# State-space stage of a fused perceiver layer: two convolution taps and the skip term as ScalarE products that VectorE adds, with another order of the lead-in

**Profile.** The page is one execution under the profiler, slowest core; times in us unless marked ns, Lnnn a source line. Parts: engine busy times, 40 slices in busy tenths (PEclk is TensorE's granted clock), DMA queues, the critical chain, the costliest instruction groups (busy, mean ns, idle before and its releaser), DMA issues. The chain is left out here.

```text
span 1562.4 us, 20783 instructions
## 1 busy us (share of the span) xinstructions
PE 1466.5 (94%) x8080; PEld 1100.3 (70%) x8080; DVE 714.6 (46%) x1454; ACT 380.8 (24%) x788; POOL 295.3 (19%) x408
## 2 busy tenths in 40 slices
PE   7889999999688899999999898999999999999998
PEld 3555565586576778787777577767787787878776
DVE  0234444449988868666865633731121212112124
ACT  1121111154645344343433111000111111111110
POOL 1011111113352333323241301240000000000003
PEclk9999999999798999999999899999999999999999
DMA  9542226400100021222123227855675857667535
GB/s 368 217 162 108 108 108 246 172 1 1 41 8 1 24 74 52 68 61 68 41 68 114 69 68 280 304 192 178 247 288 207 295 210 285 248 248 286 211 146 162
DMA packets 129837, 235.72 MB, mean 151 GB/s; under 512 B 8170, under 2 KB 40938, under 8 KB 125156
## 3 DMA queue, kind: packets, MB, share of 16 engines
q1 hardware_dynamic: 121796, 214.21, 38.5%
q0 software_dynamic: 4864, 15.21, 2.8%
q10 hardware_dynamic: 3104, 5.31, 0.9%
HBM read 217.34 MB, written 18.94 MB: 151 GB/s over the span
## 5 line engine op out<-in xcount | busy, mean ns | idle before, releaser
L2225 PEld LDWEIGHTS psC<-C_hTs,C_w 128*128 128x128 f32 x1536 | 209.3, 190 | 6.7 <-issue 6.7
L2225 PE MATMUL psC<-C_hTs,C_w 128*128 128x160 f32 x1536 | 212.1, 300 | 0.0
L2431 DVE TENSOR_TENSOR C_hTs<-C_sl,psC 128x160 f32<-128x160 f32 x128 | 41.1, 321 | 208.7 <-ACT C_sl L2301 208.7
L2233 PE MATMUL psC<-C_w,C_hTs 128*128 128x512 f32 x256 | 114.1, 598 | 0.9 <-DVE C_hTs L2431 0.8
L1081 PE MATMUL psAB<-arena,w_in_a 128*128 128x128 f32 x768 | 108.8, 278 | 5.0 <-ACT arena L1322 5.0
L2154 POOL DMA_INDIRECT C_gathered<-expert_rows,C_slot_i x16 | 16.7, 1046 | 477.5 <-DMA expert_rows<-C_gathered 472.9
L2301 ACT ACTIVATE C_sl<-psC 128x160 f32<-128x160 f32 x128 | 38.9, 304 | 266.0 <-PE psC L2225 193.3
L1081 PEld LDWEIGHTS psAB<-arena,w_in_a 128*128 128x128 f32 x768 | 97.7, 194 | 8.3 <-ACT arena L1402 5.1
L335 PEld LDWEIGHTS psAB<-arena 128*128 128x128 f32 x768 | 89.7, 195 | 15.4 <-ACT arena L512 8.9
L335 PE MATMUL psAB<-arena 128*128 128x128 f32 x768 | 93.7, 281 | 5.0 <-ACT arena L512 4.8
L2233 PEld LDWEIGHTS psC<-C_w,C_hTs 128*128 128x128 f32 x256 | 47.3, 190 | 55.6 <-issue 54.6
(11 more groups left out here) (275 smaller groups left out, 2488.9 us busy)
## 6 DMA issues: line engine op xcount, KB each, us to landing
C_w<-in_ew SPq DMA_DIRECT2D x48, 1024.0 KB, 9.5
C_w<-in_ew SPq DMA_DIRECT2D x16, 2048.0 KB, 10.8
arena<-in_sw SPq DMA_DIRECT2D x96, 256.0 KB, 3.4
arena<-in_ctxT SPq DMA_DIRECT2D x16, 1024.0 KB, 6.9
arena<-in_ctx SPq DMA_DIRECT2D x16, 1024.0 KB, 7.0
w_in_a<-in_ew SPq DMA_DIRECT2D x16, 1024.0 KB, 7.3
C_w<-in_sw SPq DMA_DIRECT2D x8, 1024.0 KB, 16.5
C_w<-in_sw SPq DMA_DIRECT2D x3, 2048.0 KB, 13.7
```

What stands on the lines that cost most here:

```text
L2225: mm = nc.tensor.matmul(ps[:, 2 + m % 3, a * CAP:(a + 1) * CAP], w_of(q, a, k, m), xsT[q][:, k, :], start=(k == 0), stop=(k == KD - 1))
L2233: mm = nc.tensor.matmul(ps[:, 5 + q, :], eT[q][:, m, 0:P], w2[q][:, m, :], start=(m == 0), stop=(m == MH - 1))
L2431: nc.vector.tensor_tensor(eT[q][:, m, :], sl[m % 2][:, 0:CAP], ps[:, 2 + m % 3, CAP:2 * CAP], ALU.mult).then_inc(s_e, 1)
```

**Old kernel.**

| | before |
|---|---|
| median of 3 runs | 1566.44 us (1564.43 to 1566.47) |
| the profiled execution | 1564.27 us |
| its span | 1562.4 us |
| TensorE (PE) busy | 1466.5 us, 94% |
| VectorE (DVE) busy | 714.6 us, 46% |
| ScalarE (ACT) busy | 380.8 us, 24% |
| GpSimd (POOL) busy | 295.3 us, 19% |
| lead-in | about 309 to 401 us of the span |
| step 0, 1 | about 401 to 459, 459 to 518 us |
| steps 2 to 7 | about 518 to 950 us |

**Reference program.**

```python
xe, z = split(x @ W_in)                  # 1024 channels each
xc = conv_b
for j in range(4):                       # taps; the kernel counts 3 as first, 0 to 2 behind it
    xc = xc + conv_w[:, j] * xp[:, j:j + L, :]
xc = silu(xc)
dt, B, C = ...                           # projections of xc; dt through softplus
y = scan(state * decay + dt * xc * B, C)
y = y + xc * D_skip                      # the skip term
y = layer_norm(y * silu(z)) @ W_out
```

**Change tried.** For tiles 2 to 7 ScalarE multiplies taps 1 and 2 into buffers that are free then (`t0`, `pos`), for tile 1 tap 2 alone (`vT`), and VectorE adds each with one instruction over the whole tile. The skip term is written into `y` by ScalarE as a product, and the scan's first sum is added to it. ScalarE does both in `step` between the first taps of tile t+2 and the shared expert's silu. The scaling of W_out (`gains`) moves from ahead of step 0 into step 0. In the lead-in the last tile of attention and the first state-space tiles are put in another order on all four engines, and `st` changes places with `vend` and `tmp` in SBUF.

```diff
+    def taps_apart(t):
+        return ((), ((2, vT[:].rearrange("p (m t) -> p m t", m=MC)),))[t] if t < 2 else ((1, t0), (2, pos))
@@ ScalarE
+        def taps(t):
+            if t >= 2:
+                act.wait_ge(s_front, sum(fronts(i) for i in range(t)))
+            for j, apart in taps_apart(t):
+                act.wait_ge(s_xz, 4 * t + 2)
+                for m in range(MC):
+                    nc.scalar.activation(apart[:, m, :].rearrange("p (b t) -> p b t", b=2), xe[:, m, :, j:j + L],
+                                         ACT.Identity, scale=chan[:, m, j:j + 1]).then_inc(s_tap, 1)
+        def skips(t, q):
+            act.wait_ge(s_xc, t + 1)
...
+            for m in range(MC):
+                nc.scalar.activation(y[q][:, m, :], xc[q][:, m, :], ACT.Identity,
+                                     scale=chan[:, m, 6:7]).then_inc(s_skip, 1)
@@ ScalarE, step
             if more2:
                 input_transposed(t + 2)
                 projections_in(t + 2, q, [0, 1])
+                taps(t + 2)
+            if more:
+                skips(t + 1, 1 - q)
             shared(t, 1)
             states_transposed(t)
             shared(t, 2)
...
             if more2:
                 convolved(t + 2, q)
+            if t == 0:
+                gains()
             shared(t, 3)
@@ VectorE, convolution
+                if j in apart:
+                    dve.wait_ge(s_tap, MC * (2 * t - 3 + j if t > 1 else 1))
+                    add = nc.vector.tensor_tensor(xc[q][:], xc[q][:], apart[j][:], ALU.add)
...
@@ VectorE, inside_chunks, distance 0
-                    chain(t, nc.vector.tensor_tensor(four(y[q], 0), four(v[0], 0), weight(0), ALU.mult))
+                    chain(t, nc.vector.tensor_tensor(four(tmp, 0), four(v[0], 0), weight(0), ALU.mult))
+                    dve.wait_ge(s_skip, MC * (t + 1))
+                    chain(t, nc.vector.tensor_tensor(y[q][:], y[q][:], tmp[:], ALU.add))
...
-        def skip(t, q):
-            chain(t, *[nc.vector.scalar_tensor_tensor(y[q][:, m, :], xc[q][:, m, :], chan[:, m, 6:7], y[q][:, m, :],
-                                                      ALU.mult, ALU.add) for m in range(MC)])
@@ GpSimd, lead-in
-            for t in range(Z):
+            for t in range(Z - 1):
                 A.step(t, t % 2, True)
-            B.rsqrt(0, 0)
-            B.rsqrt(0, 1)
+            A.step(Z - 1, (Z - 1) % 2, True, B.first_rsqrts)
...
             B.b_by_chunk(0)
+            B.first_products()
             A.rsqrt(3, Z - 1)
             A.biased(Z)
-            B.first_products()
@@ TensorE, lead-in
+            B.input_transposed(0)
             A.cross_energies(Z, Z % 2)
-            B.input_transposed(0)
...
             B.projection_in(0, 2)
-            A.hidden(Z - 1)
+            B.input_evicted(0, 1)
+            B.projection_in(0, 3)
             A.contexts_transposed(Z)
             B.projection_x(0, 0)
-            B.input_evicted(0, 1)
-            B.projection_in(0, 3)
             B.time_steps(0)
+            A.cross_values(Z)
+            A.hidden(Z - 1)
             B.input_transposed(1)
-            A.cross_values(Z)
@@ ScalarE, lead-in
             B.convolved(0, 0)
-            A.relu(Z - 1)
+            B.projections_in(0, 0, [3])
             A.contexts_transposed(Z)
             B.projection_x(0)
-            B.projections_in(0, 0, [3])
             B.magnitudes(0)
+            B.softplus(0)
+            B.skips(0, 0)
+            A.relu(Z - 1)
             B.input_transposed(1)
-            B.softplus(0)
             B.projections_in(1, 1, [0])
             B.pair_weights(0)
+            B.decays(0)
             A.x2_transposed(Z)
-            B.decays(0)
             B.projections_in(1, 1, [1])
+            B.taps(1)
...
             B.softplus(1)
-            B.gains()
@@ VectorE, lead-in
-            B.first_inputs()
+            A.step(Z - 1, (Z - 1) % 2, True, B.first_inputs)
...
             B.convolution(0, 0, range(3))
-            A.x2_normed(Z, Z % 2)
             B.softplus(0)
             B.running_sums(0, 0)
+            A.x2_normed(Z, Z % 2)
             B.states_wanted(0)
-            B.inside_chunks(0, 0, [0])
+            B.inside_chunks(0, 0, range(5))
             A.x3_sum(Z - 1)
             A.result(Z - 1)
             B.convolution(1, 1, range(3))
-            B.inside_chunks(0, 0, range(1, 5))
```

More of the change, by code:

```diff
@@ L297, in prologue, with step @@
             pool.wait_ge(s_w["rest"], 16 * 5)
-        def step(t, q, more):
+        def step(t, q, more, beside=None):
             if t >= 2:
@@ L305, in step @@
                 rsqrt(1, t + 1)
+            if beside:
+                beside()
             rsqrt(2, t)
@@ L739, in attention @@
     return pieces(sync=sync, gpsimd=gpsimd, tensor=tensor, scalar=scalar, vector=vector, s_e=s_e, s_c_mm=s_c_mm,
-                  s_q_mm=s_q_mm, s_c=s_c, s_f1_mm=s_f1_mm, s_z3=s_z3, s_done=s_done, s_ownx=s_ownx)
+                  s_q_mm=s_q_mm, s_c=s_c, s_x2=s_x2, s_z2=s_z2, s_z3=s_z3, s_done=s_done, s_ownx=s_ownx)
 def filler():
@@ L860, in state_space @@
     s_c0 = sem("B_conv_first")
+    s_tap = sem("B_tap")
     s_conv = sem("B_conv")
+    s_skip = sem("B_skip")
     s_xc = sem("B_xc")
@@ L915, in stand_alone, with fronts @@
         eng.sem_inc(s_passed, 1)
+    def taps_apart(t):
+        return ((), ((2, vT[:].rearrange("p (m t) -> p m t", m=MC)),))[t] if t < 2 else ((1, t0), (2, pos))
+    def fronts(t):
+        return 3 + (2 * MC if t < 2 else MC + 1)
     def flat(t):
@@ L978, in gpsimd, with first_rsqrts @@
     def gpsimd(pool):
+        def first_rsqrts():
+            rsqrt(0, 0)
+            rsqrt(0, 1)
         def cleared():
@@ L1032, in first_products @@
         def first_products():
-            pool.wait_ge(a.s_f1_mm, NT)
+            pool.wait_ge(a.s_x2, NT)
             chunk_products(0, 0, range(FIRST_PAIRS))
@@ L1052, in step @@
             rsqrt(2, t)
-        return pieces(cleared=cleared, rsqrt=rsqrt, pairs=pairs, b_by_chunk=b_by_chunk, first_products=first_products,
+        return pieces(first_rsqrts=first_rsqrts, cleared=cleared, pairs=pairs, b_by_chunk=b_by_chunk, first_products=first_products,
                       last_products=last_products, step=step)
@@ L1339, in projections_in @@
                                          ACT.Silu).then_inc(s_xz, 1)
+        def taps(t):
[9 more added lines that the diff above has]
+            if t == 0:
+                act.wait_ge(a.s_z2, NT)
+            elif t >= 2:
+                act.wait_ge(s_out, t - 1)
+            for m in range(MC):
+                nc.scalar.activation(y[q][:, m, :], xc[q][:, m, :], ACT.Identity,
+                                     scale=chan[:, m, 6:7]).then_inc(s_skip, 1)
         def convolved(t, q):
-            act.wait_ge(s_conv, MC * t + MC)
+            act.wait_ge(s_conv, MC + t)
             nc.scalar.activation(xc[q][:], xc[q][:], ACT.Silu).then_inc(s_xc, 1)
@@ L1461, in scalar @@
         return pieces(decay_rates=decay_rates, input_transposed=input_transposed, projections_in=projections_in,
-                      convolved=convolved, projection_x=projection_x, magnitudes=magnitudes, softplus=softplus,
-                      pair_weights=pair_weights, decays=decays, offset_in=offset_in, gains=gains, step=step)
-    OWN_F, OWN_C, OWN_B = 2 * MC + 3, 2 * Q - 1 + MC, 2 * (Q - 2) + 3
+                      convolved=convolved, projection_x=projection_x, magnitudes=magnitudes, softplus=softplus, taps=taps, skips=skips,
+                      pair_weights=pair_weights, decays=decays, offset_in=offset_in, step=step)
+    OWN_C, OWN_B = 2 * Q, 2 * (Q - 2) + 3
     def vector(dve):
@@ L1475, in vector, with front @@
         done = {"front": 0, "chain": 0, "back": 0}
-        def front(t, *instructions):
+        def front(*instructions):
             for ins in instructions:
@@ L1480, in front @@
             done["front"] += len(instructions)
-            dve.wait_ge(s_front, OWN_F * t + done["front"])
+            dve.wait_ge(s_front, done["front"])
         def chain(t, *instructions):
@@ L1517, in convolution @@
             if 0 in taps:
-                done["front"] = 0
                 dve.wait_ge(s_chan, 16)
@@ L1524, in out @@
                 return xc[q][:, m, :].rearrange("p (b t) -> p b t", b=2)
+            apart = dict(taps_apart(t))
             for j in taps:
+                if j in apart:
+                    dve.wait_ge(s_tap, MC * (2 * t - 3 + j if t > 1 else 1))
+                    add = nc.vector.tensor_tensor(xc[q][:], xc[q][:], apart[j][:], ALU.add)
+                    if j < 2:
+                        front(add)
+                    else:
+                        add.then_inc(s_conv, 1)
+                    continue
                 ins = [nc.vector.scalar_tensor_tensor(out(m), xe[:, m, :, j:j + L], chan[:, m, j:j + 1], out(m),
@@ L1529, in convolution @@
                 if j < 2:
-                    front(t, *ins)
+                    front(*ins)
```

(20 more changed lines are left out.)

**Estimate beforehand.** TensorE waits for VectorE's chain in the lead-in and steps 0 and 1; from step 2 the shared expert fills TensorE and only its waits count. Terms +13.6, +5 and -6 sum to +13 us: 1579 us, 1564 to 1590 in 8 of 10 cases.

**Outcome.** The edit cost 2.1% of the run time.

| | before | changed |
|---|---|---|
| median | 1565.55 us (1564.43 to 1566.47, 4 runs) | 1599.47 us (1595.8 to 1600.17, 4 runs) |
| ratio | | 1.0206, interval 1.0188 to 1.0223 |
| the profiled execution | 1564.27 us | 1595.8 us |
| its span | 1562.4 us | 1594.1 us |
| VectorE busy | 714.6 us | 689.8 us |

What follows compares the result with a forecast made beforehand.

Steps and rivals of the forecast that it cites:

- the stall of steps 2 to 5: Steps 2 to 5: TensorE waits for the product behind the expert's silu, 3.5 us per step, step 2 some 3.1; +13.6 us.
- The term of steps 0 and 1: Steps 0 and 1: late state copies delay the sum from states 2 to 5 us, VectorE's skip returns 1 each; about +5.
- that of the lead-in: Ahead of step 0: VectorE's idle time filled, TensorE's stalls shrink, but tile 1's input copy and convolution come later; -6 us.
- the gap: Lead-in: VectorE's idle 16.41 us was to be filled with time-step work.
- The second stall: Ahead of step 0: TensorE's stall of 5.16 us, which was behind the gains, should shrink.
- VectorE's 3 us per tile: VectorE, per tile: 24 multiply-adds, 6.7 us, give way to three adds of 1.2 to 1.5 us; about 3 us less.

**Why the prediction was right or wrong.**

The prediction was 1579 us, 1564 to 1590; the kernel took 1599.47 us against 1565.55. The direction and the stall of steps 2 to 5 were right. The term of steps 0 and 1 was too small by far, and that of the lead-in had the wrong sign. Between the profiled executions the forecast's +13.6, +5 and -6 us came out as +13.4, +17.8 and +3.0, and steps 6 and 7, for which it had no term, gave back 2.6.

**The main cause is the place of ScalarE's new products.** They stand ahead of the shared expert's silu and of the copies of the transposed states, and TensorE waits behind both. With the products moved behind the copies in every step and nothing else changed, the kernel took 1567.09 us, ratio to before 0.9994 (0.9976 to 1.0012). The 32 us that this gives back are nearly all of the loss of 34 us.

**Steps 2 to 5, forecast +13.6 us: right.** Each step was said to stall for 3.1 to 3.5 us, as 7.4 us of products (7.2 measured) stand ahead of the silu. The steps grew by 3.20, 3.21, 3.26 and 3.71 us, 13.4 us in all; TensorE's idle time ahead of the down product went from 0 to 2.95 us in step 3. With the products moved, the lengths of steps 3 to 5 came back to within 0.1 us.

**Steps 0 and 1, forecast +5 us: this step failed.** They lost 13.99 and 3.77 us, 17.8 in all. The forecast had the sum from states 2 to 5 us later. It began 6.9 us later within step 0 (32.56 us after the step's start against 25.64) and 4.2 us later within step 1. So the delay itself was taken too small. And the forecast had no term for TensorE's clock. In the 9.24 us of idle time the granted clock fell to 0.50, and the sum took 7.09 us against 3.79, the pair products 3.62 against 1.95, the output product 8.92 against 7.13. With TensorE kept at work during the two waits, for 9.1 and 8.4 us, and ScalarE's order left as it was, the kernel took 1587.92 us, 11.6 us less by the medians; steps 0 and 1 were 6.5 and 1.5 us shorter, so 8.0 of their 17.8 us are priced to the low clock behind those waits. The other 9.7 us stayed, about twice the forecast. The profile before had shown the pattern on a small scale: over 427 to 431 us the granted clock was 0.50, in a stretch in which TensorE was busy for 2.24 of 4 us.

**A like wait cost 14 us in step 0 and 4 us in step 1.** The sum from states was 6.9 and 4.2 us late; behind its start step 0 lost another 7.1 us and step 1 gained 0.4. TensorE's wait for VectorE's gated sum (3.48 us in step 0 and 4.28 us in step 1 of the kernel before) went in both, so part of the delay was already paid. In step 0 the W_out scaling of 5.0 us now stands ahead of tile 2's projection copies as well: TensorE waits 2.04 us there and not 0.35, and behind that wait, at granted clocks of 0.59 and 0.56, two groups of products took 3.52 and 8.92 us, which took 2.02 and 7.13 us both before the change and in step 1. That is 5.0 of the 7.5 us between the two steps. With the scaling back ahead of step 0, and the products behind the copies, the kernel was 1.4 us slower, not faster, so the scaling is a shift and not the cause.

**The lead-in, forecast -6 us: wrong sign.** Step 0 begins 3.0 us later. VectorE's idle time of 16.41 us became one of 15.17 us, because the time-step work now ahead of attention's norm waits itself for ScalarE's softplus; the forecast called the gap filled. TensorE's stall of 4.93 us did go (0.67 us left), but the norm of attention's last tile but one now stands behind the first scan, TensorE waited 3.68 us for its sum, and the eight 128x512 instructions behind that wait took 5.24 us, which had taken 3.60 us before the change. The second stall hardly changed (4.53 us against 5.16), although the W_out scaling had left: softplus of tile 1, later by then, stood in its place. Put back where it was, together with GpSimd's order, that norm made the kernel with moved products start step 0 4.2 us earlier, and 1561.64 us long against 1567.09; but the lead was gone by the start of step 1 and the intervals overlap. So the rows show what makes the lead-in longer, and what that costs the whole kernel stays open.

**VectorE's 3 us per tile bring little by themselves.** VectorE was 24.8 us less busy over the kernel. With the products well placed, the kernel is still only level with the one before (0.9994), and with the norm back in its place too it is 0.2% faster (0.9978, interval 0.996 to 0.9995). From step 3 on the steps are as long as they were: TensorE sets their length. In step 1 the gain depends on the clock. With the products moved and nothing else, TensorE waited 0.35 us for VectorE's gated sum and not 4.28, but with the granted clock at 0.50 from 483 to 503 us and at 0.53 over the next 4 us the output product took 9.07 us and not 7.13, and the step took 60.90 us against 60.10. In the two further kernels, in which that product took 7.13 us, step 1 took 58.04 and 57.99 us, 2.1 us less than before the change.

**What to carry to other kernels.**

Work moved to an idle engine is priced by what stands behind it in that engine's queue, not by the engine's busy share: ScalarE was busy 24% of the time, and 7.2 us per step in the wrong place of its queue cost 32 us over the kernel. Before moving work, look in the timeline for the next thing that the bottleneck engine wants from the receiving engine, and put the new work behind it. Where TensorE will wait longer as a result, add the slower clock afterwards to the wait, and take it as a range: in this case the same products behind the same wait took 3.79 us or 6.61 us.

**What the runs showed of the hardware that was not expected.**

The clock stays low long after a wait. In the changed kernel the granted clock was 0.50 in each stretch from 424 to 445 us, though TensorE was busy 15.79 of the 16 us from 429 us on. With idle time filled by products of an identity and a matrix of ones, 424 to 432 us ran at 1.00; it was lower only later, 0.71 over 432 to 437 us, a stretch in which TensorE waited 1.61 us for VectorE.

The length of the wait just before does not tell how long. With the products moved behind the copies, a wait of 1.58 us stood ahead of 20 us (483 to 503 us) at a granted clock of 0.50, with TensorE busy for 18.70 of them. With the W_out scaling put back as well, the sum from states took 3.79 us in step 0 and 6.61 us in step 1, both behind a wait of 2.28 us. So a wait is not priced by its length alone; here the clock's part was priced by filling the waits, 8.0 us in steps 0 and 1.

The time of an execution goes with its mean granted clock. Of the ten of the kernel with moved products, the three of 1561 us had a mean granted clock of 0.969, and the two of 1570 us one of 0.964.
